# A graph network's last layer: dot products with a per-partition scalar, slot by slot, in place of a product over two axes and an addition

## The edit

The tile `dots` loses its axis dimension. Per dot product, the product of two axes for both slots at once (one instruction, 128 elements a partition) becomes one product by the first axis value per slot (two instructions of 32 elements, the axis value a scalar of each partition). The addition of the two parts (one instruction, 64 elements) becomes a multiply-add per slot: the second axis' rows times its axis value plus `dots` (two instructions of 32 elements). The last of each pair does the semaphore increment. The increment of `rows_used` is gone, and `b_done` takes its place among the semaphores that the load of `pay` waits for.

```diff
--- before.py
+++ after.py
@@ -2294,7 +2294,7 @@
             uv = sbi("weighted_v", [P, PAIR, 2, 3, CV])
             F, G_ = two("product1", [P, PAIR, 3 * P]), two("product2", [P, PAIR, 3 * P])
             f_t, g_t = two("product1_turned", [P, 3 * P]), two("product2_turned", [P, 3 * P])
-            dots = sbi("dot_parts", [P, PAIR, 2, CV])
+            dots = sbi("dot_parts", [P, PAIR, CV])
             crossed, crossed_back = two("crossed", [P, PAIR, 3, CV]), two("crossed_back", [P, PAIR, 3, CV])
             th, gate = sbi("half_tanh", [P, PAIR, MS]), sbi("twice_gate", [P, PAIR, CV])
             spread, val_sum, val_v = sbi("spread", [P, PAIR, 3, CV]), sbi("val_sum", [P, PAIR, 3, CV]), sbi("val_v", [P, PAIR, 3, CV])
@@ -2327,9 +2327,9 @@
             once = ("ux_made", "uv_made", "a_done", "a_scaled", "a_crossed", "msg_made", "shrunk", "dot_uv_made", "a_dots_made",
                     "leaky_made", "leaky_scaled", "spread_made", "val_summed", "b_dots_made", "head_spread_made", "head_summed",
                     "logits_done", "alphas_made", "tanh_done", "gate_made", "lsum_made", "a3_made", "a3_turned", "a3_copied", "heads_done",
-                    "max_made", "drop_made", "max_gathered", "shrink_done", "ea_made", "ex_done", "sg_made", "val_made", "b_done", "z_made", "summed", "acc_done")
+                    "max_made", "drop_made", "max_gathered", "shrink_done", "ea_made", "ex_done", "sg_made", "val_made", "z_made", "summed", "acc_done")
             twice = ("f_turned", "f_copied", "g_turned", "g_copied", "masked", "max_taken")
-            rows_readers = ("rows_used", "b_scaled", "b_crossed")
+            rows_readers = ("b_done", "b_scaled", "b_crossed")
             plain = ("cleared", "steps", "pool_steps", "pe_seen", "pool_seen", "sp_seen", "dve_seen")
             m = {n: semi(n) for n in ahead + once + twice + rows_readers + plain}
             credit = {n: 1 for n in once} | {n: 2 for n in twice} | {n: 3 for n in rows_readers}
@@ -2616,6 +2616,19 @@
                         TT(hot[u][:, :, :], free(K["iota_f"][:, 1:2], [0, PAIR], [1, P]),
                            free(pay[u][:, 0, D_LOC:D_LOC + 1], [SW, PAIR], [0, P]), ALU.is_equal).then_inc(m["hot_made"], 1)
 
+                    def axis(q, s, i):
+                        return pay[q][:, s, D_E4 + 1 + i:D_E4 + 2 + i]
+
+                    def first_axis(q, rows, made):
+                        for s in range(PAIR):
+                            ins = nc.vector.tensor_scalar(dots[:, s, :], rows[:, s, :], axis(q, s, 0), None, ALU.mult)
+                        ins.then_inc(m[made], 1)
+
+                    def second_axis(q, rows, to, done):
+                        for s in range(PAIR):
+                            ins = nc.vector.scalar_tensor_tensor(to[:, s, AT_D:MS], rows[:, s, :], axis(q, s, 1), dots[:, s, :], ALU.mult, ALU.add)
+                        ins.then_inc(m[done], 1)
+
                     onehot(0, 16)
                     with dve.Fori(0, TURNS // TURN) as it:
                         dve.reg_load(bin_regs, bins[0:1, bass.ds(it * TURN, TURN + 1)])
@@ -2657,11 +2670,11 @@
                             wait("masked", 0, 1)
                             nc.vector.tensor_reduce(qm[:, 2:4], p_m[:, :, :], AX.X, ALU.max).then_inc(m["max_taken"], 1)
                             wait("dot_uv_made")
-                            TT(dots[:, :, :, :], uv[:, :, 0, 0:2, :], y1(u, [1, 2], [0, CV]), ALU.mult).then_inc(m["a_dots_made"], 1)
+                            first_axis(u, uv[:, :, 0, 0, :], "a_dots_made")
                             wait("max_taken")
                             TT(mn[:, :], top_b, qm[:, :], ALU.max).then_inc(m["max_made"], 1)
                             wait("a_dots_made")
-                            TT(f[:, :, AT_D:MS], dots[:, :, 0, :], dots[:, :, 1, :], ALU.add).then_inc(m["a_done"], 1)
+                            second_axis(u, uv[:, :, 0, 1, :], f, "a_done")
                             wait("max_made")
                             TT(drop[:, :], top_b, mn[:, :], ALU.subtract).then_inc(m["drop_made"], 1)
                             wait("logits_done")
@@ -2689,10 +2702,9 @@
 
                             wait("g_turned", -1)
                             wait("val_made")
-                            TT(dots[:, :, :, :], val_v[:, :, 0:2, :], y1(prev, [1, 2], [0, CV]), ALU.mult).then_inc(m["b_dots_made"], 1)
+                            first_axis(prev, val_v[:, :, 0, :], "b_dots_made")
                             wait("b_dots_made")
-                            dve.sem_inc(m["rows_used"], 1)
-                            TT(g[:, :, AT_D:MS], dots[:, :, 0, :], dots[:, :, 1, :], ALU.add).then_inc(m["b_done"], 1)
+                            second_axis(prev, val_v[:, :, 1, :], g, "b_done")
 
                             wait("ex_done")
                             wait("heads_done")
```

## The computation

```python
def _cg_tp(s, v, y0, y1, w_ss, w_sv, w_vs, w_vv0, w_vv1):
    out_s = jnp.concatenate([w_ss * s * y0[:, None], w_vv0 * (jnp.einsum('eci,ei->ec', v, y1) / SQRT3)], axis=-1)
    out_v = jnp.concatenate([(w_sv * s)[:, :, None] * y1[:, None, :], (w_vs * jnp.ones_like(v[..., 0]))[..., None] * v * y0[:, None, None], (w_vv1 * jnp.ones_like(v[..., 0]))[..., None] * (jnp.cross(v, y1[:, None, :]) / SQRT2)], axis=1)
    return (out_s, out_v)
...
    m1_s, m1_v = _cg_tp(msg_s, msg_v, y0, y1, ...)
    a = (m1_s @ W_alpha).reshape(e, H, AS_)
...
    val_v = val_v * jax.nn.sigmoid(val_s @ Wg)[..., None]
    val_s = jax.nn.sigmoid(val_s)
    m2_s, m2_v = _cg_tp(val_s, val_v, y0, y1, w2_ss, w2_sv, w2_vs, w2_vv0, w2_vv1)
```

## The kernel as it stood

| | |
|---|---|
| median of 3 runs | 11398.27 us |
| lowest and highest | 11385.65 and 11405.33 us |
| the profiled execution | 11388.4 us, span 11386.6 us |
| busy over the span | PE 8092.4, PEld 5878.1, DVE 7750.5, ACT 4482.1, POOL 7651.8 us |
| first and last start of L2660, one instruction per turn, 432 of them | 7208.5 and 11297.5 us |

### One profiled run, no edit

The page is one execution under the profiler, slowest core; times in us unless marked ns, Lnnn a source line. Parts: engine busy times, 40 slices in busy tenths (PEclk is TensorE's granted clock), DMA queues, the critical chain, the costliest instruction groups (busy, mean ns, idle before and its releaser), DMA issues. The chain is left out here.

```text
span 11386.6 us, 241272 instructions
## 1 busy us (share of the span) xinstructions
PE 8092.4 (71%) x60118; PEld 5878.1 (52%) x60119; DVE 7750.5 (68%) x25495; ACT 4482.1 (39%) x14978; POOL 7651.8 (67%) x12370
## 2 busy tenths in 40 slices
PE   3222222399995766665777777788888888888887
PEld 1000000177774444444544543677777777777776
DVE  6333333388885444444555568789999999989997
ACT  0000000066661111111222200577666766776665
POOL 2777777777775777772777600577777777777775
PEclk8555666599997888886999988899999999999998
DMA  5111111033333333331333387000000000000000
GB/s 150 28 28 28 28 28 28 22 77 77 77 77 65 77 77 77 77 77 50 92 91 91 76 162 140 23 21 21 21 21 21 21 21 21 21 21 21 21 21 22
DMA packets 904516, 604.08 MB, mean 53 GB/s; under 512 B 652893, under 2 KB 834355, under 8 KB 901720
## 3 DMA queue, kind: packets, MB, share of 16 engines
q0 software_dynamic: 235616, 359.73, 12.5%
q1 hardware_dynamic: 655992, 203.58, 10.0%
q10 hardware_dynamic: 12480, 35.51, 0.8%
HBM read 518.74 MB, written 79.56 MB: 53 GB/s over the span
## 5 line engine op out<-in xcount | busy, mean ns | idle before, releaser
L1298 POOL DMA_INDIRECT l1s_node_rows<-node_table,l1s_edge_rows x1216 | 1300.9, 1070 | 465.0 <-issue 367.6
L2374 POOL DMA_INDIRECT l_source_rows<-node_table,l_edge_rows x866 | 854.2, 986 | 940.1 <-DMA l_edge_rows<-rows_by_dst 691.4
L558 PE MATMUL rank<-onehots,upper_h 128*128 128x427 f16 x812 | 368.1, 453 | 1387.3 <-DVE pos L509 1380.1
L508 DVE CUSTOM_DVE_ANT_0 junk<-rank,onehots 128x401 f16<-128x401 f32 x812 | 457.9, 564 | 1164.6 <-POOLq L582 1164.6
L1643 POOL DMA_INDIRECT l2s_node_rows<-node_table,l2s_edge_rows x864 | 859.0, 994 | 457.1 <-issue 262.7
L879 POOL DMA_INDIRECT l_source_rows<-node_table,l_edge_rows x880 | 879.2, 999 | 279.1 <-issue 210.9
L578 POOL DMA_INDIRECT rows_by_src<-row_s,pos_i x812 | 782.2, 963 | 418.3 <-issue 414.0
L558 PEld LDWEIGHTS rank<-onehots,upper_h 128*128 128x128 f16 x812 | 81.2, 100 | 1865.3 <-DVE pos L509 1864.2
L578 POOL DMA_INDIRECT rows_by_dst<-row_d,pos_i x812 | 784.3, 966 | 267.4 <-issue 267.1
L1409 ACT COPY l1s_outer<-l1s_p_outer 128x1024 f32<-128x1024 f32 x304 | 307.7, 1012 | 1397.6 <-PE l1s_p_outer L1383 1284.7
L1380 PE MATMUL l1s_p_outer<-l1s_edge_by_node,l1s_node_rows 128*64 128x128 f32 x4864 | 408.5, 316 | 572.1 <-DMA l1s_node_rows<-node_table,l1s_edge_rows 471.9
(11 more groups left out here) (562 smaller groups left out, 26858.6 us busy)
## 6 DMA issues: line engine op xcount, KB each, us to landing
l_xv_by<-h_turned_l SPq DMA_DIRECT2D x120, 320.0 KB
l_source_rows<-node_table,l_edge_rows POOLq DMA_INDIRECT x1746
l_xs_by<-h_turned_l SPq DMA_DIRECT2D x40, 640.0 KB
l1s_edge_rows<-rows_by_src SPq DMA_DIRECT2D x1216, 19.5 KB
l1s_node_rows<-node_table,l1s_edge_rows POOLq DMA_INDIRECT x1216
rows_by_src<-pad_rows_s ACTq DMA_DIRECT2D x16, 1053.0 KB
l2s_edge_rows<-rows_by_src SPq DMA_DIRECT2D x216, 78.0 KB
l_edge_rows<-rows_by_dst SPq DMA_DIRECT2D x220, 72.0 KB, 2.1
```

The source lines that it names most:

```text
L508: nc.vector.tensor_tensor_reduce(junk[:, t % SETS, RS], rank[:, 1, t % STREAMS, RS], hots[:, t, RS], 1.0, 0.0, ALU.mult, ALU.add, pos[:, k ...
L1298: pool.indirect_dma_start(xg[q][:, s, :], None, table, bass.IndirectOffsetOnAxis(ap=pay[q][:, s, S_DST:S_DST + 1].bitcast(U32), axis=0)).t ...
L2374: pool.indirect_dma_start(xg[u][:, s, :], None, K["table0"], bass.IndirectOffsetOnAxis(ap=pay[u][:, s, D_SRC:D_SRC + 1].bitcast(U32), axis ...
```

## On the chip

The kernel now needs 1.1% more time.

The changed kernel took 11519.96 us (median of 6 runs, 11507.85 to 11531.99) against 11394.44 us (median of 6, 11380.89 to 11405.33) for the kernel before, measured beside it. The ratio is 1.0112, with a 95% interval of 1.0099 to 1.0125: slower by about 126 us. 432 turns make that 0.29 us a turn. The profiled execution has a span of 11532.9 us.

A forecast was written before the change was run, and what follows sets the result against it. The prediction took in-order VectorE as the edge loop's limit. A 40 ns gain in the first dot product and 46 ns loss in the second netted 6 to 20 ns a turn, about +7 us over 432 turns: 11405 us, range 11355 to 11460.

The forecast's parts named there:

- the price of a short instruction: Eight dot instructions on VectorE: 32 elements take about 173 ns, 80 ns of it hidden, so each adds about 100 ns.
- a fall from 521 to 400 ns: Message's (first) dot product: 468 + 213 less two overlaps of 80 is 521 ns; four short instructions are 400.
- allowance for POOL: First dot product: 174 of 468 ns, probably POOL on the same memory, may strike the new instructions; only 40 ns gain counted.
- The slow case: Edge loop: a 130 ns floor per short instruction costs 240 ns a turn, half absorbed: 11450 us; slower was given 0.30.
- the 174 ns: First dot product's two-axis product: the part of its 468 ns above the clean 294, probably POOL on the same memory.
- The opposite case: First dot product: the 174 ns vanish with the scalar operand, a turn gains 74 ns: 11366 us; faster was given 0.25.
- A stall that absorbs part of either shift: Later L2670 in the turn, 574 ns for 128 elements, shows a stall that absorbs part of a gain or loss.
- What a turn adds on VectorE moves the end: Last layer's edge loop: VectorE, busy 917 us of 1000, is the limit and runs in order, unless a wait absorbs it.
- the wait of 153 ns for the own result: Value's (second) dot product: an idle of 153 ns, kept both in the 580 ns before and the 626 after.
- 46 ns lost less 40 gained: Per turn: the second dot product goes from 580 to 626 ns, 46 lost; the first gains 40 after POOL's part.
- the 20 that the net was given as its upper end: Edge loop: the net loss was put at 6 to 20 ns a turn, about +7 us by 432 turns.

## Looking back

### Why the prediction was wrong

The forecast was 11405 us, no change that matters, with a range of 11355 to 11460; measured were 11520 us, 1.12% slower (ratio 1.0099 to 1.0125), above the range.

**The main cause.** Each of the eight short instructions reads its factor, one value for each partition, from SBUF, and that costs some 60 ns: 239 and 250 ns against 179 and 190 ns with a constant in the same eight instructions. With the constants the kernel took 11381 us, a little less than before the change. The four of the message's dot product make VectorE 279 ns longer (544 to 823 ns, measured with POOL's cross product of the message taken away); four times 60 ns are most of it. In that stretch POOL makes its cross product, and it holds a VectorE instruction that has two SBUF inputs until its own running instruction has ended. Before, the last one held was the leaky instruction (L2670). Being late, VectorE now stands only at the max step (L2666 before) when POOL's last instruction ends. The spread multiply (267 ns, from PSUM) and the leaky instruction (199 ns to the next start) then come on top, before the logit sums for which POOL waits. POOL's idle rose from 1.19 to 1.56 us a turn, and the turn, by 285 ns, from 9494 to 9779. With the spread multiply put ahead of the max step, the same instructions took 9578 ns a turn and 11435 us.

**The step that failed first: the price of a short instruction.** The prediction took 173 ns for 32 elements and 100 ns from one to the next, from plain tensor instructions. That holds without the scalar operand: the steps with a constant are 94 and 109 ns. With it they are 143 to 169 ns where POOL does not hold them. For the message's half it forecast a fall from 521 to 400 ns before its allowance for POOL; the four take 620 ns (143, 146, 169 and 162) even with nothing holding them. The trace before has such a pair of prices: in the setup of this layer one line scales 128 elements by a scalar of each partition in 281 ns and by a constant in 227 ns. The slow case that the prediction named, 130 ns each, was nearest, and still too low. It counted 240 ns of added work a turn with half of it absorbed; measured were 279 ns in the message's half, paid in full, and about 166 in the value's half, nearly all absorbed.

**The allowance for POOL was right in kind, too small in effect.** The prediction put the 174 ns by which the message's two-axis product exceeds the value's down to POOL, as probable: without POOL's cross product that product takes 287 ns instead of 468. It let this excess only take away from the gain, down to 40 ns; that a hold could move to another instruction and lengthen the turn was not in it. The opposite case that it named, that this excess would vanish with the scalar operand, is refuted: the two products with one tensor input were held too, 333 ns beside the cross product and 239 without it. The Trainium skill, "SBUF — State Buffer", section "Who interferes with whom", says that a VectorE instruction with two SBUF inputs contends with a GpSimd instruction that reads SBUF, and calls what they share an exclusive lock. This trace agrees: the held instructions end a median 148 to 161 ns after POOL's (those of four elements 18 to 24 ns after it). The same section says that an instruction in a two-port mode contends too; that would cover the held one-tensor products, but no run here shows in which mode they ran.

**"A stall that absorbs part of either shift" failed.** The stall was the 574 ns of the leaky instruction: it was the last one that POOL held. VectorE's delay of 279 ns did use it up (275 ns after), but the hold moved to the max step (326 to 490 ns), and more work than before was left between POOL's last instruction and the logit sums (892 ns before, 1267 after). Of the message's delay nothing was absorbed in the end.

**"What a turn adds on VectorE moves the end" failed for the value's half.** The change in that half alone, with about 166 ns more work, gave 11407 us, ratio 1.0006 (0.9997 to 1.0016), and the change in the message's half alone 11523 us, the whole loss. The value's dot product stands behind the logit sums. A later VectorE only has less to wait there, for the heads' matmuls or for POOL at the next turn's first dot instruction (a step of 246 ns with both halves changed, 478 ns with the message's alone). The bound was not VectorE's sum of work, for which its 917 us of 1000 were taken; it was a loop: VectorE's logit sums, POOL's casts, cross product of the value, gathers and cross product of the message, then VectorE again from the held instruction to the next logit sums.

**Two small terms.** In the value's half the prediction kept the wait of 153 ns for the own result in both sums. With the separate increment of `rows_used` gone, this gap fell to about 35 ns. It lies in the half that does not count. And the terms give 46 ns lost less 40 gained, 6 ns a turn; the 20 that the net was given as its upper end have no term. Neither matters beside the 285 ns measured.

**What stays open.** POOL's idle grew by 370 ns a turn and the turn by 285: the rest of POOL's cycle became 85 ns shorter, in its cross product of the message (2.05 to 1.96 us), perhaps because VectorE then disturbed it less; no run isolates that. How much faster the kernel would be in the loop alone can't be read from the runs either, since without POOL's cross product of the message both kernels stay at about 9.41 us a turn, with VectorE waiting for TensorE's heads.

### What to carry to other kernels

Splitting a small VectorE instruction to use a scalar of each partition has to be priced from an instruction with that operand, not from a plain one of the same length: here 60 ns more each, on a step of about 100. Before adding VectorE's steps up, find the loop: see what the other engine waits for (here POOL's first cast, for the logit sums) and ask which side of that hand-over the change is on. Where a duration on VectorE changes with its place and not with its size, compare its end with POOL's ends. An instruction that reads PSUM and is not held, such as the spread multiply here, can be put where the others are held: that gave back 201 ns of a turn of 9779.

### What the runs showed of the hardware

- A 32-element VectorE instruction: step 94 ns (product) and 109 ns (multiply-add) with a constant, 155 and 169 ns with a scalar of each partition from SBUF. The Trainium skill, "Vector Engine (DVE) Microarchitecture Reference", section "Measured stream behaviour on trn2", has about 75 ns for each instruction and 1.04 ns for each element; by that a step would be an estimated 108 ns. The steps with a constant are near it, and the scalar operand comes on top.
- A POOL elementwise instruction holds VectorE's instructions with two SBUF inputs to its end, four elements or 128 alike (the 4-element max step: 155 ns free, 490 ns on average in the changed kernel), and the products with one tensor input and a scalar of each partition as well (239 free, 333 held). A VectorE instruction that started within 6 ns of POOL's passed unheld (150 ns for the 4-element new maximum, in 155 of some 370 turns).
- A wait for the result of the instruction just ahead, with a separate semaphore increment behind the wait, made a gap of 153 ns; without the increment about 35 ns (after the change, and 34 ns before it where such a wait stands alone, ahead of the weighing of the heads: L2708).
